# A two-layer attention and mixture-of-experts kernel: constants made once, semaphores cleared a stage later, and a reordered start of the second attention

**Trace summary.** The page is one execution under the profiler, slowest core; times in us unless marked ns, Lnnn a source line. Parts: engine busy times, 40 slices in busy tenths (PEclk is TensorE's granted clock), DMA queues, the critical chain, the costliest instruction groups (busy, mean ns, idle before and its releaser), DMA issues. The chain is left out here.

```text
span 2051.6 us, 49498 instructions
## 1 busy us (share of the span) xinstructions
PE 1845.8 (90%) x14556; PEld 1565.5 (76%) x14557; DVE 1170.5 (57%) x2799; ACT 866.3 (42%) x1885; POOL 769.7 (38%) x1292
## 2 busy tenths in 40 slices
PE   5999996679999999999985899999739989999997
PEld 4888885458888888888874677777538878888886
DVE  4888885864333333333335788888466755444443
ACT  2766764943222222222223666666432233222222
POOL 4877774023323333233221223233234433333333
PEclk9999998789999999999997999999869999999999
DMA  6511111201111111111114711211012233333332
GB/s 211 197 41 44 38 39 37 81 19 29 31 26 27 29 26 30 26 26 30 26 21 138 249 59 58 64 54 57 29 52 80 82 68 53 51 54 53 54 53 39
DMA packets 116455, 122.10 MB, mean 60 GB/s; under 512 B 21568, under 2 KB 105536, under 8 KB 116384
## 3 DMA queue, kind: packets, MB, share of 16 engines
q1 hardware_dynamic: 90224, 85.85, 13.4%
q0 software_dynamic: 26160, 35.34, 10.5%
HBM read 64.12 MB, written 48.63 MB: 55 GB/s over the span
## 5 line engine op out<-in xcount | busy, mean ns | idle before, releaser
L56 DVE TENSOR_TENSOR f0r_hT_low<-bank,f0r_hT_high 128x512 fp32r<-128x512 f32 x134 | 92.7, 692 | 324.1 <-ACT f0r_hT_high L1530 324.1
L1520 ACT ACTIVATE f0r_sg<-bank 128x512 f32<-128x512 f32 x134 | 80.1, 598 | 461.7 <-PE bank L1445 461.7
L733 ACT COPY a_weightsT<-bank 128x512 f32<-128x512 f32 x256 | 148.1, 592 | 108.9 <-PE bank L899 105.9
L1445 PE MATMUL bank<-high,f0r_xT_high 128*128 x536 | 180.3, 417 | 9.0 <-issue 8.3
L1445 PE MATMUL bank<-low,f0r_xT_high 128*128 x536 | 167.5, 394 | 0.0
L1445 PE MATMUL bank<-high,f0r_xT_low 128*128 x536 | 166.9, 392 | 0.0
L728 ACT ACTIVATE a_scores<-a_scores 128x512 f32<-128x512 f32 x256 | 161.0, 641 | 10.0 <-POOL a_scores L394 9.6
L899 PE MATMUL bank<-ident,a_scores 128*128 128x128 f32 x1024 | 155.4, 280 | 0.7 <-ACT a_kT L717 0.4
L394 POOL TENSOR_TENSOR a_scores<-a_scores,a_mx 128x512 f32<-128x512 f32 x128 | 131.8, 1041 | 46.3 <-DVE a_mx L515 46.1
L1520 ACT ACTIVATE f1r_sg<-bank 128x512 f32<-128x512 f32 x71 | 42.5, 598 | 247.2 <-PE bank L1445 247.2
L899 PEld LDWEIGHTS bank<-ident,a_scores 128*128 128x128 f32 x1024 | 116.4, 144 | 24.1 <-issue 20.6
(11 more groups left out here) (278 smaller groups left out, 4757.0 us busy)
## 6 DMA issues: line engine op xcount, KB each, us to landing
f1r_xin<-slots_in SPq DMA_DIRECT2D x71, 128.0 KB, 2.1
slots_in<-a_zeros SPq DMA_DIRECT2D x32, 258.0 KB, 2.7
a_ctxT<-ctx SPq DMA_DIRECT2D x64, 128.0 KB, 2.1
raw<-L_ffn_w SPq DMA_DIRECT2D x2, 4096.0 KB, 15.7
X<-a_xw SPq DMA_DIRECT2D x64, 128.0 KB, 2.0
sums<-a_xw SPq DMA_DIRECT2D x32, 128.0 KB, 1.8
raw_down<-L_ffn_w SPq DMA_DIRECT2D x1, 4096.0 KB, 18.6
rows<-r_rows SPq DMA_DIRECT2D x32, 128.0 KB, 1.7
```

The lines of the kernel that those rows point to most:

```text
L56: return dve.tensor_tensor(out, whole, high.bitcast(F32), ALU.subtract)
L733: act.copy(PTs[:, j % 2, :], PT[j % 2][:]).then_inc(pt_copied, 1)
L1445: last = pe.matmul(out, lhs(a, c), w(b, c), start=start and number == 0 and c == 0, stop=stop and number == 2 and c == chunks - 1)
L1520: act.activation(sg[:, r, :], Gb[r][:], ACT.Silu).then_inc(silu_done, 1)
```

**Old kernel.**

- three runs: 2051.77, 2054.47, 2054.76 us
- profiled execution: 2053.29 us; span in the trace 2051.6 us
- granted PE clock, mean: 0.96
- PE busy: 1845.8 us (90%)
- DVE busy: 1170.5 us (57%)
- ACT busy: 866.3 us (42%)
- POOL busy: 769.7 us (38%)
- PE by fortieths of the span: 5999996679999999999985899999739989999997
- second attention's block begins: at 1077.43 us
- second router's first POOL instruction: at 1484.74 us

**Computes.**

```python
def reference(x, ctx_1024, mask_1x1xSxS2_fk1, ...):      # two layers
    x = x + _L0_xattn_ref(_layernorm(x, axis=-1), ctx_1024, ctx_1024, mask, Wq, bq, Wk, bk, Wv, bv, Wo, bo)
    x = x + _L0_ffn_ref(_layernorm(x, axis=-1), router_w, router_b, w1, w3, w2)      # 4 experts, F=1024, top 2
    x = x + _L1_xattn_ref(_layernorm(x, axis=-1), ctx_1024, ctx_1024, Wq, Wk, Wv, Wo, bo, q_gamma, q_beta, k_gamma, k_beta)
    x = x + _L1_ffn_ref(_layernorm(x, axis=-1), ln_scale, ln_bias, gate_w, Wg, Wu, Wd, sWg, sWu, sWd)   # 8 experts, F=512, top 2
    return x

def _L1_xattn_ref(q, k, v, ...):
    qp = _layernorm(q @ Wq, q_gamma, q_beta)
    kp = _layernorm(k @ Wk, k_gamma, k_beta)
    vp = v @ Wv
    ...                                        # 16 heads, softmax
    return x @ Wo + bo

def _L1_ffn_ref(x, ...):
    xn = (xf - mu) * jax.lax.rsqrt(var + LN_EPS) * ln_scale + ln_bias
    probs = jax.nn.softmax(xn @ gate_w.T, axis=-1)
    tk_probs, tk_idx = jax.lax.top_k(probs, 2)
    ...
    out = _swiglu(xf, sWg, sWu, sWd)           # the shared expert
    for e in range(8):
        out = out + w[:, e:e + 1] * _swiglu(xf, Wg[e], Wu[e], Wd[e])
    return out
```

**Change tried.** The number tables are made once, by POOL at the start of the first attention. A stage's semaphores are cleared by POOL in the midst of the stage after it, so the block between stages is gone. In the second attention ACT's queue loads the vectors, the router's weights and `bo`; the column mean of `Wq` is taken by PE from the weights as loaded, ahead of the row means, and the router's products come two steps later. In the second router DVE makes the low parts of the shared weights, one before its wait for `prefix` and two at its end.

```diff
     def phase_sems(self, ctx, prefix):
-        def clear():
-            with self.nc.Block() as block:
-                @block.gpsimd
-                def _(pool):
-                    for s in taken:
-                        pool.sem_clear(s)
+        taken, sems = [], ExitStack()
+        def retire():
+            self.retired[1].close()
+            self.retired = taken, sems
...
-        ctx.callback(clear)
+        ctx.callback(retire)
+    def clear_retired(self, pool):
+        for s in self.retired[0]:
+            pool.sem_clear(s)
+    def numbers(self, pool, taken, ready):
...
+        link(pool.memset(self.upper[:], 1.0))
+        pool.affine_select(out=self.upper[:], ...)
+        pool.memset(self.ones[:], 1.0)
+        link(pool.iota(ints[:, 0, 0:8], ...))
+        pool.tensor_copy(self.idx_rev[:], ints[:, 0, 0:8])
...
 # attention, sync
-                else:
-                    for r, dst in cols.items():
-                        vector(dst, io[f"L1_{'ffn' if r.startswith('ln') else 'xattn'}_{r}"])
-                    vector(rw_raw, moe.router.rearrange("(c p) e -> p c e", p=P))
-                vector(bo, io[f"L{layer}_xattn_bo"].partition_broadcast(P))
+                    vector(bo, io["L0_xattn_bo"].partition_broadcast(P))
 # attention, gpsimd
             pool.memset(zeros[:], 0.0).then_inc(zeros_set, 1)
+            if first:
+                core.numbers(pool, ints, numbers_made)
+            else:
+                core.clear_retired(pool)
 # attention, vector (prepare_second keeps half, spread, rw and q_cols)
-                for a, w in enumerate((wq, wk)):
-                    dve.tensor_reduce(w_mean[:, a, :], w[:], AX.X, ALU.add)
+            def centre_weights():
+                dve.wait_ge(w_loaded, 48)
+                dve.tensor_reduce(w_mean[:, 1, :], wk[:], AX.X, ALU.add)
+                dve.wait_ge(mean_done, 1)
+                dve.tensor_tensor(wq[:], wq[:], PT[1][:, 0:D].unsqueeze(1).broadcast_to([P, KC, D]), ALU.subtract)
+                dve.drain()
+                dve.tensor_reduce(w_mean[:, 0, :], wq[:], AX.X, ALU.add)
+                dve.drain()
+                dve.tensor_scalar(w_mean[:], w_mean[:], 1.0 / D, None, ALU.mult)
+                dve.drain()
                 for a, w in enumerate((wq, wk)):
-                    last = dve.tensor_tensor(w[:], w[:], w_mean[:, a, :].unsqueeze(2).broadcast_to([P, KC, D]), ALU.subtract)
-                last.then_inc(spread_ready, 1)
+                    dve.tensor_tensor(w[:], w[:], w_mean[:, a, :].unsqueeze(2).broadcast_to([P, KC, D]),
+                                      ALU.subtract).then_inc(centred, 1)
...
                 if isinstance(i, int) and i == -4:
+                    centre_weights()
                     prepare_second()
-                if isinstance(i, int) and i == -3:
+                if isinstance(i, int) and i == -2:
                     prepared_rows()
 # attention, scalar
+            else:
+                for r, dst in cols.items():
+                    act.dma_start(dst[:], io[f"L1_{'ffn' if r.startswith('ln') else 'xattn'}_{r}"]).then_inc(vec_loaded, 16)
+                act.dma_start(rw_raw[:], moe.router.rearrange("(c p) e -> p c e", p=P)).then_inc(vec_loaded, 16)
+                act.dma_start(bo[:], io["L1_xattn_bo"].partition_broadcast(P)).then_inc(vec_loaded, 16)
 # attention, tensor, body_second
-                if isinstance(i, int) and i == -3:
-                    prepare()
                 if isinstance(i, int) and i == -2:
+                    pe.wait_ge(centred, 2)
+                if isinstance(i, int) and i == -4:
+                    pe.wait_ge(init, 3)
+                    project(PT[1][:, 0:D], lambda c: average[:], lambda c: wq[:, c, :]).then_inc(mean_done, 1)
+                if isinstance(i, int) and i == -1:
+                    prepare()
+                if isinstance(i, int) and i == 0:
                     pe.wait_ge(prepared, 1)
 # router, gpsimd
-            link(pool.memset(upper[:], 1.0))
...
-            if second:
-                for which in range(3):
-                    pool.wait_ge(shared_high, which + 1)
-                    rest(pool, core.shared(1, which), core.shared(None, which), core.shared(0, which))
+            core.clear_retired(pool)
 # router, tensor and vector
-            pe.wait_ge(consts, 7 if second else 8)
-            dve.wait_ge(consts, 7 if second else 8)
+            def shared_low(which):
+                dve.wait_ge(shared_high, which + 1)
+                rest(dve, core.shared(1, which), core.shared(None, which), core.shared(0, which))
...
+            if second:
+                shared_low(0)
             dve.wait_ge(prefix, 1)
...
             if second:
+                shared_low(1)
+                shared_low(2)
                 return
 # experts: POOL clears after the scatter (shared expert) or at tile 1 (routed); a last block clears after the last stage
```

More of the change, by code:

```diff
@@ L117, in phase_sems @@
     def phase_sems(self, ctx, prefix):
-        taken = []
-        def clear():
-            with self.nc.Block() as block:
-                @block.gpsimd
-                def _(pool):
-                    for s in taken:
-                        pool.sem_clear(s)
+        taken, sems = [], ExitStack()
+        def retire():
+            self.retired[1].close()
+            self.retired = taken, sems
         def sem(name):
@@ L132, in sem, with link @@
             return taken[-1]
-        sems = ctx.enter_context(ExitStack())
-        ctx.callback(clear)
-        return sem
+        ctx.callback(retire)
+        return sem
+    def clear_retired(self, pool):
+        for s in self.retired[0]:
+            pool.sem_clear(s)
+    def numbers(self, pool, taken, ready):
+        made = [0]
+        def link(ins):
+            made[0] += 1
+            ins.then_inc(ready, 1)
+            pool.wait_ge(ready, made[0])
+        ints, nt = taken, self.nt
+        link(pool.memset(self.upper[:], 1.0))
+        pool.affine_select(out=self.upper[:], in_=self.upper[:], compare_op=ALU.is_gt, fill=0.0, base=0,
+                           pattern=[[1, P]], channel_multiplier=-1)
+        pool.memset(self.ones[:], 1.0)
+        link(pool.iota(ints[:, 0, 0:8], pattern=[[-1, 8]], base=8, channel_multiplier=0))
+        pool.tensor_copy(self.idx_rev[:], ints[:, 0, 0:8])
+        link(pool.iota(ints[:, 1, :], pattern=[[1, P]], base=0, channel_multiplier=0))
+        pool.tensor_copy(self.count_up[:], ints[:, 1, :])
+        link(pool.iota(ints[:, 2, 0:nt], pattern=[[P, nt]], base=0, channel_multiplier=0))
+        pool.tensor_copy(self.tok_no[:], ints[:, 2, 0:nt])
+        link(pool.iota(ints[:, 3, 0:2 * nt].rearrange("p (w t) -> p w t", w=2), pattern=[[0, 2], [P, nt]], base=1,
+                       channel_multiplier=1))
+        pool.tensor_copy(self.meta[:, :, :, 1].rearrange("p t w -> p w t"),
+                         ints[:, 3, 0:2 * nt].rearrange("p (w t) -> p w t", w=2))
+        link(pool.iota(ints[:, 4, 0:1], pattern=[[0, 1]], base=1 + nt * P, channel_multiplier=1))
+        pool.tensor_copy(self.spare[:], ints[:, 4, 0:1])
     def sem(self, name):
@@ L218, in attention @@
             mask = sb("mask", [P, P])
+            ints, numbers_made = sb("ints", [P, 5, P], mybir.dt.int32), sem("numbers_made")
             xn = sb("xn", [P, 2, D])
@@ L245, in attention @@
         pre_done, spread_ready, zeros_set = sem("pre_done"), sem("spread_ready"), sem("zeros_set")
+        mean_done, centred = sem("mean_done"), sem("centred")
         ctx_loaded = [sem("ctx_loaded0"), sem("ctx_loaded1")]
@@ L584, in prepare_second @@
                     dve.tensor_scalar(rw[:, c, :], rw_raw[:, c, :], cols["ln_scale"][:, c:c + 1], None, ALU.mult)
-                dve.wait_ge(w_loaded, 48)
                 dve.drain()
@@ L588, in prepare_second @@
                     for r in range(PAR):
-                        dve.tensor_scalar(q_cols[:, a, r, :], cols[name][:], half[:, r:r + 1], None, ALU.mult)
-                for a, w in enumerate((wq, wk)):
-                    dve.tensor_reduce(w_mean[:, a, :], w[:], AX.X, ALU.add)
+                        last = dve.tensor_scalar(q_cols[:, a, r, :], cols[name][:], half[:, r:r + 1], None, ALU.mult)
+                last.then_inc(spread_ready, 1)
+            def centre_weights():
[5 more added lines that the diff above has]
+                dve.tensor_reduce(w_mean[:, 0, :], wq[:], AX.X, ALU.add)
                 dve.drain()
@@ L604, in prepared_rows @@
                 else:
-                    dve.tensor_scalar(st["rb"][:], G[:, 0:E], 1.0, None, ALU.mult)
-                    dve.tensor_tensor(wq[:], wq[:], O[:, 0:D].unsqueeze(1).broadcast_to([P, KC, D]), ALU.subtract)
+                    dve.tensor_scalar(st["rb"][:], O[:, 0:E], 1.0, None, ALU.mult)
                 dve.tensor_tensor(rw[:], rw[:], O[:, D:D + E].unsqueeze(1).broadcast_to([P, KC, E]),
@@ L960, in prepare @@
             def prepare():
-                pe.wait_ge(init, 3)
```

(48 more changed lines are left out.)

**After the run.** New time over old: 0.9927, so faster.

The kernel after took 2037.56 us (median of 4 runs, 2037.19 to 2038.35), the kernel before 2053.15 us beside it. The ratio is 0.9927, 95% interval 0.9915 to 0.994: faster by 15.6 us, half of what was forecast, and 1.6 us above the upper end of the range.

What follows compares the result with a forecast made beforehand. PE was taken to bound the expert and attention loops, and a serial chain the passages between stages. The passage terms summed to 31 us off 2054.5, about 2023 us, range 2013 to 2036.

Steps and rivals of the forecast that it cites:

- The terms for the passages: Between stages, where PE idles and a serial chain sets the time: savings summing to 31 us.
- the first router's start: DVE's 8.77 us pause before the first router: clears and tables leave, a barrier and the last stores' landing stay; 7.3 us saved.
- the second's: DVE's 7.41 us pause before the second router: clears and tables leave this path, one barrier stays; 6.6 us saved.
- the way to the second attention: Its block begins after 4.87 us on POOL, part waiting for the last scatter, part clears; 1.5 us saved.
- the low parts of the shared weights moved from POOL to DVE: Second router: POOL's subtractions stretch DVE operations, losing 5.7 us; DVE pays some 2.8 subtractions on its path; 2.9 us net.
- the three smaller passages: Three smaller passages, such as the 1.43 us one, give about 3.5 us together.
- the start of the second attention: Start to first key product, 21.3 us: vectors land earlier, folding overlaps loads, context tile about 11.5 us in; 9.5 us saved.
- The named way to a slower end: Fewer pauses lower PE's granted clock from 0.96 to 0.94 over 1846 us busy, giving about 2060 us; slower 0.02.

**Why the prediction was wrong.**

**The main cause: the routed expert loops got slower, by 8.8 and 2.9 us, because the new tables pushed their working tiles to another place in SBUF.** The prediction said that PE bounds the expert loops and that the change leaves those loops alone, and gave them no term. PE's instructions there are the same, but the addresses are not: the tables lie ahead of the weights, and the working tiles' address modulo 64 went from 32 to 0 while that of the low and down weights stayed at 32. The mean matmul of the down product with the low weights went from 276 to 281 ns, a tile of the first experts from 9.36 to 9.51 us, at full granted clock. The kernel before with nothing but these addresses took 2066.13 us, against 2051.02 us beside it; the kernel after with the old addresses took 2025.86 us and not 2037.56 (25.2 us less than the kernel before beside it, and not 15.6); and with 32 unused bytes a partition ahead of the working tiles it took 2027.66 us. The two loops are 11.7 of the 15.4 us by which the outcome fell short of the forecast. That is the step that failed: code that a change leaves alone was taken for time that it leaves alone.

**The terms for the passages came out near their sizes, but for one, and their sum was 28.7 us where about 31 was forecast.** Measured against forecast: the first router's start 6.7 us (7.3), the second's 7.1 (6.6), the way to the second attention 1.6 (1.5), the low parts of the shared weights moved from POOL to DVE 3.2 (2.9), the three smaller passages 4.0 (3.5), the start of the second attention 6.1 (9.5). The 3.2 us rest on the reading that POOL's subtractions had stretched the DVE operations beside them, and the traces bear it out: three operations with two inputs in SBUF took 2.46, 2.01 and 2.46 us beside POOL's three, the reductions with one input between them 0.42, and with the subtractions off POOL the same three take 0.42 to 0.43. The Trainium skill agrees (SBUF — State Buffer, section "SBUF: two separate sides"): DVE and GpSimd share a pair of ports, and of a DVE operation with two inputs in SBUF and a GpSimd operation that reads SBUF the one that starts first holds the pair for its whole length.

**The start of the second attention was the one term too large, by 3.4 us.** The forecast let the first key product wait only for its context tile, 11.5 us after the start; it came after 15.20 us. DVE works in order, and tile 1's statistics stood behind the folding of the weights, with PE's transposes behind those and the two products behind the transposes. With these statistics moved ahead of the folding the key product came after 13.54 us, and what PE waited for then was the folded `wk`; so the order in DVE's queue is shown for 1.7 us, and the rest is the folding itself and the products behind it. The products ran at the lower clock, 1.9 us each.

A further 1.6 us went between the first key product and the last logits (382.8 for 381.2 us), although the steady tiles there kept their spacing of 11.05 and 11.39 us. The first logits came 57.0 us after the key product and not 56.0, with 10.4 us of that at the lower clock where it had been 4.1; and the first spacing of the logits grew from 15.1 to 16.1 us, with a stretch of 3.4 us at the lower clock inside it both times. In three traced runs with the same stage (the old addresses in the kernel after, everything at a multiple of 64, tile 1's statistics moved ahead) the clock rose some 9 us earlier and did not fall in that spacing, which took 12.4 to 13.5 us, and from the first key product to the last logits they took 376.8 to 377.5 us. In the two with 32 bytes ahead of the high weights or of the working tiles it rose as late as in the kernel after, and they took 382.2 and 383.0 us. What decides between them is open, and it need not be the kernel: of the four executions with the old addresses the traced one took 2022.15 us at a mean clock of 0.970, the other three 2025.56 to 2026.93 us at 0.967.

**The named way to a slower end did not happen.** It was a granted clock lower on average, 0.94 for 0.96; the mean after is 0.967. PE's busy time did grow by 14.6 us, but by slower matmuls at the full clock and some more work at the lower one (40 matmuls ahead of the clock's rise in the second attention, for 22).

**What stays open** is the mechanism behind the remainder of 64. The runs show that the working tiles and the low and down weights have to agree in it, since 32 with 32 and 0 with 0 are both fast; 9.40 and 4.80 us with the high weights at another remainder say that these matter little. Some 2.8 us of the first loop stayed lost when the 32 unused bytes stood ahead of the high weights or of the working tiles, and came back with everything at a multiple of 64 (627.5 us from its first to its last transpose); why is open too. The working tiles are read by PE and written by ACT and DVE, and which of the two meets the place was not tried.

**What to carry to other kernels.**

A table that is made once and kept is not free for the stages that never read it: it moves every tensor behind it. When a change adds or removes an SBUF tensor, compare the spacing of steady tiles in loops that it doesn't touch, and if PE is as busy at the same clock with fewer matmuls done, compare addresses modulo 64; here 32 unused bytes gave back some 8.7 of the 11.4 us that the two loops had lost. And when a chain is folded into a prologue, go through each engine's queue in its order: what stands behind the fold waits for it, even if its own data came long before.

**What the runs showed that was not expected.**

- The pace of fp32r matmuls depends on where operands begin in SBUF, at addresses that are all multiples of 32 bytes: 9.51 for 9.36 us a tile. The Trainium skill has a rule on reading within 16-byte lines (SBUF — State Buffer, "Specifications (TRN2)"). As these addresses are all multiples of 16, it would make no difference between them; the runs show one.
- The Trainium skill says (SBUF — State Buffer, "SBUF: two separate sides") that of the engines only DVE and GpSimd contend, and that PE never waits on anyone. No wait of PE is seen here either, its busy time just grows; whether something contends inside it no run here shows.
- With the weights and the routed experts' working tiles at multiples of 64 the kernel took 2020.2 us, 32 us less than the kernel before beside it. That this is near the sum forecast for the passages is in part luck: against the kernel with 32 bytes ahead of the working tiles, 5.5 us of it in the traces come from the second attention, where the clock rose 9.6 us earlier, and 2.5 us from the first experts.
- The shared expert's working tiles stand behind a tile of 4128 bytes, so by the same reckoning they never agreed with its weights, which lie among the high weights, in any of these kernels. Its tile took 4.86 to 4.87 us in all of them, as slow as a tile of the second experts in the kernel after. A kernel in which they agree was not run.
